# First attention: an epsilon moved into the square root's bias, and the first chunk's transposes moved between the projection tiles

### What is the reference?

```python
x = hidden_states                                   # after a layer norm without weights
q = (x @ Wq.T).reshape(b, t, H, D); k = ...; v = ...   # H = D = 16
q = layer_norm(q * gamma + beta); k = layer_norm(k * gamma + beta)   # var + 1e-5
attn = tril((q * D**-0.5) @ k.T) ** 2
o = attn @ v / (attn.sum(-1) + 1e-5)
return o @ Wo.T
```

### What does the change do?

DVE no longer adds the epsilon to the sums of squares: ACT's square root takes it as a bias, a column of the constants. One semaphore (l0_vr0) goes, and the constants' columns 80 and 81 hold the two epsilons. TensorE makes chunk 0's transposes after the projection of tile 5, before tiles 6 and 7, and ACT copies them out after the square roots of tiles 4 and 5.

```diff
@@ scalar engine
                 act.wait_ge(sem("l0_vs"), 2 * j + 2)
-                nc.scalar.activation(SD[:, r, 0:H0], VS[:, r, 0:H0], ACT.Sqrt, scale=1.0).then_inc(sem("l0_sd"), 1)
-                nc.scalar.activation(SD[:, r, H0:], VS[:, r, H0:], ACT.Sqrt, scale=1.0 / D0).then_inc(sem("l0_sd"), 1)
-            act_turned(act, 0)
+                if j == 0:
+                    act.wait_ge(sem("ld_cst"), 16)
+                nc.scalar.activation(SD[:, r, 0:H0], VS[:, r, 0:H0], ACT.Sqrt, bias=CST[:, 80:81], scale=1.0)\
+                    .then_inc(sem("l0_sd"), 1)
+                nc.scalar.activation(SD[:, r, H0:], VS[:, r, H0:], ACT.Sqrt, bias=CST[:, 81:82], scale=1.0 / D0)\
+                    .then_inc(sem("l0_sd"), 1)
+                if j == 2:
+                    act_turned(act, 0)
@@ vector engine
                     dve.wait_ge(sem("l0_csq"), tt + 1)
-                    nc.vector.reduce_sum(VS[:, tt], SQ[:, tt % 2], axis=AX.X).then_inc(sem("l0_vr0"), 1)
-                    dve.wait_ge(sem("l0_vr0"), tt + 1)
-                    nc.vector.tensor_tensor(VS[:, tt], VS[:, tt], CST[:, 80:112], ALU.add).then_inc(sem("l0_vs"), 1)
+                    nc.vector.reduce_sum(VS[:, tt], SQ[:, tt % 2], axis=AX.X).then_inc(sem("l0_vs"), 1)
@@ tensor engine
                 last.then_inc(sem("l0_qkv"), 1)
-
-            pe.wait_ge(sem("ones"), 4)
-            l0_turn(pe, 0, 0)
-            l0_turn(pe, 0, 1)
+                if tt == 5:
+                    pe.wait_ge(sem("ones"), 4)
+                    l0_turn(pe, 0, 0)
+                    l0_turn(pe, 0, 1)
+
@@ layout
-    cst[:, 80:96], cst[:, 96:112] = EPS * D0, EPS * D0
+    cst[:, 80], cst[:, 81] = EPS * D0, EPS
```

### What does the profiler show before the change?

The page is one execution under the profiler, slowest core; times in us unless marked ns, Lnnn a source line. Parts: engine busy times, 40 slices in busy tenths (PEclk is TensorE's granted clock), DMA queues, the critical chain, the costliest instruction groups (busy, mean ns, idle before and its releaser), DMA issues.

```text
span 774.8 us, 14367 instructions
## 1 busy us (share of the span) xinstructions
PE 695.8 (90%) x4838; PEld 578.7 (75%) x4838; DVE 502.5 (65%) x918; ACT 412.1 (53%) x847; POOL 344.0 (44%) x334
## 2 busy tenths in 40 slices
PE   4979996999999988999699999999999999998998
PEld 3658885679999876787487777777777777788787
DVE  4476764598887825588566666666666666645563
ACT  4235553646565334256666666666666666640440
POOL 5256643433434304478533636363636363623310
PEclk9789999999999999999799999999999999999899
DMA  4014000950000000000000000000000000210001
GB/s 152 1 65 210 3 2 13 285 152 0 0 0 0 2 0 1 0 1 1 0 15 15 15 15 14 14 14 14 14 14 14 14 14 14 97 55 1 1 0 55
DMA packets 9674, 25.07 MB, mean 32 GB/s; under 512 B 3425, under 2 KB 7137, under 8 KB 8929
## 3 DMA queue, kind: packets, MB, share of 16 engines
q1 hardware_dynamic: 9632, 24.51, 10.0%
HBM read 23.40 MB, written 1.11 MB: 32 GB/s over the span
## 4 chain that ended last, share of the span: by engine, by line
PE 60%; DVE 17%; issue 10%; ACT 9%; POOL 1%; DMA 1%; ACTq 0%; DVEq 0%; SPq 0%; POOLq 0%
PE PS L153 11%; PE PS L154 10%; PE PS L155 10%; DVE RT L933 7%; PE PS L863 4%; PE PS L874 4%; PE PS L876 3%; PE PS L845 3%; ACT P L927 2%; PE PS L850 2%; PE PS L846 2%; ACT OLO L940 2%; PE PS L597 2%; PE PS L304 2%; DVE PTL L888 1%
## 5 line engine op out<-in xcount | busy, mean ns | idle before, releaser
L927 ACT ACTIVATE P<-PS,RT 128x1024 f32<-128x1024 f32 (+7 forms) x128 | 95.0, 743 | 59.3 <-DVE RT L933 59.1
L888 DVE TENSOR_TENSOR PTL<-PS,PTH 128x512 fp32r<-128x512 f32 x192 | 103.2, 553 | 27.8 <-ACT PTH L883 25.3
L883 ACT CAST PTH<-PS 128x512 fp32r<-128x512 f32 x192 | 88.3, 479 | 50.7 <-PE PS L863 48.5
L933 DVE TENSOR_REDUCE RT<-PS 128x1 f32<-128x1024 f32 (+7 forms) x128 | 95.2, 750 | 25.6 <-PE PS L850 25.1
L863 PE MATMUL PS<-IDF,P 128*128 128x128 f32 x576 | 83.4, 276 | 12.1 <-DVE PTL L888 12.1
L874 PE MATMUL PS<-PTH,KVHL 128*128 128x512 f32 x192 | 75.3, 399 | 15.2 <-DVE PTL L888 14.6
L863 PEld LDWEIGHTS PS<-IDF,P 128*128 128x128 f32 x576 | 65.8, 140 | 25.4 <-DVE PTL L888 16.1
L845 PE MATMUL PS<-KH,QH 128*128 128x512 f32 x192 | 74.1, 386 | 7.7 <-DVE KL L1541 6.1
L850 PE MATMUL PS<-KH,QL 128*128 128x512 f32 x192 | 72.4, 377 | 0.0
L976 POOL TENSOR_TENSOR QT<-QT,RLB 128x1024 f32 (+1 forms) x8 | 24.1, 3017 | 101.9 <-DVE QT L946 101.9
L846 PE MATMUL PS<-KL,QH 128*128 128x512 f32 x192 | 67.3, 350 | 0.0
(11 more groups left out here) (269 smaller groups left out, 1848.8 us busy)
## 6 DMA issues: line engine op xcount, KB each, us to landing
RLB<-sums SPq DMA_DIRECT2D x16, 256.0 KB, 3.3
WO<-in_wo SPq DMA_DIRECT2D x1, 3072.0 KB, 28.6
UP<-in_up SPq DMA_DIRECT2D x1, 2560.0 KB, 9.1
DOWN<-in_down SPq DMA_DIRECT2D x1, 2560.0 KB, 15.3
WQN<-in_wqn SPq DMA_DIRECT2D x1, 1536.0 KB, 6.1
WV<-in_wv SPq DMA_DIRECT2D x1, 1536.0 KB, 13.9
GU<-in_gu SPq DMA_DIRECT2D x1, 1536.0 KB, 8.6
X<-in_x SPq DMA_DIRECT2D x2, 512.0 KB, 3.9
```

What stands on the lines that cost most here:

```text
L883: nc.scalar.copy(PTH[:, n % 4, group_cols(n)], pt_bank(n)).then_inc(sem("a_h"), 1)
L888: nc.vector.tensor_tensor(PTL[:, n % 4, cols], pt_bank(n), f(PTH[:, n % 4, cols]), ALU.subtract)\
L927: nc.scalar.activation(p_rows(tt)[:, 0:(tt + 1) * P], s_view(i), ACT.Exp, bias=NM[:, c:c + 1], accum_out=LS[:, c:c + 1]).then_inc(sem("a_p ...
L933: nc.vector.tensor_reduce(NM[:, c:c + 1], s_view(i), axis=AX.X, op=ALU.max, negate=True).then_inc(sem("a_m"), 1)
```

### How fast was the old version?

| | before |
|---|---|
| time, median of 3 | 774.49 us |
| profiled execution, time / span | 776.56 us / 774.8 us |
| TensorE busy | 695.8 us (90%) |
| VectorE (DVE) busy | 502.5 us (65%) |
| ScalarE (ACT) busy | 412.1 us (53%) |
| GpSimd (POOL) busy | 344.0 us (44%) |
| share of the chain that ended last | PE 60%, DVE 17%, issue 10%, ACT 9% |

### Faster or slower?

Change in run time: -0.59%.

The changed kernel takes 771.04 us (median of 8 runs, 769.29 to 773.74) where the kernel before takes 775.07 us (median of 8, 774.32 to 776.97): ratio 0.9941, 95% interval 0.9927 to 0.9955 (the two medians alone give 0.9948). It is faster, by 4.0 us at the medians and 3.5 to 5.7 us by the interval.

The account below looks back on a forecast made before the run. DVE's late chain, not TensorE, was taken as the limit where the change acts. An earlier state (2.8 us) plus a possibly held clock (up to 2.7 us, partly lost again) made 3.7 us: 770.8 us, range 769.2 to 772.7 us.

Parts of the forecast that it names:

- Main cause: DVE's chain before chunk 0 is late through the small epsilon add: 0.19 us alone, 3.31 us while GpSimd forms key features.
- The path: From projection to chunk 0's state: tile 5's rows near 45.4 us, not 49.8; state near 52.1, not 54.90; 2.8 us won.
- The feared other side: Transposes between tiles wait for rows held by GpSimd, clock falls, tiles 6 and 7 run half speed: 776.3 us; slower 0.04.
- The clock: Over the remaining 2.5 us standstill before the state, full clock may hold, giving up to 2.7 us more, part lost again.
- Its upper bound of 2.7 us: Most that a held clock would give in state, transposes and features behind the standstill: 2.7 us.
- the feared meeting of DVE's query features with GpSimd's key features: In chunk 2, DVE's query features would now meet GpSimd's key features, losing part of the clock's gain; no separate size.
- The moved transposes: Chunk 0's copied transposes are ready before the projection ends; TensorE goes straight on to scores, ending at 49.6 us.

### Why was the prediction right, and where its sum was off?

**Main cause: shown.** The time came from a DVE add of 32 elements a partition, tile 4's, that waited for GpSimd. An add took 0.19 us alone, but 3.39 us in tile 2 and 3.31 us in tile 4 while GpSimd formed key features (3.68 us), and it ended with them (46.72 and 46.68 us). With the epsilon put into the square root's bias and nothing else changed, the kernel took 770.51 us where the kernel before took 775.46 (ratio 0.9938, interval 0.9916 to 0.9960), the same as the full change (0.9941, interval 0.9927 to 0.9955). With the adds kept and GpSimd's second key features moved behind tile 7, tile 4's add fell to 0.19 us and the kernel took 771.90 us (0.9961, interval 0.9933 to 0.9989). So it was the meeting and not the add. Of the two meetings, tile 4's was enough: in that run tile 2's add still waited 3.50 us, and yet chunk 0's state started as early as without any add (9.94 and 9.90 us after tile 5's square, 13.05 in the kernel before). What freeing tile 2's add alone would give was not run.

The add's own work was worth nothing. Where it met nobody, the way from the start of tile 7's reduction to the reciprocal of tiles 6 and 7 took 1.32 us before (50.51 to 51.83) and 1.28 us after (47.00 to 48.28): the bias makes a root 0.32 us instead of 0.23, and the two roots together eat what the 0.19 us add gave. (The Trainium skill, page "ScalarE: Activation LUTs", section "What ACT_TABLE_LOAD costs", gives about 93 ns for a bias that is read from a column; the trace agrees, with 0.09 us.) For the pair of tiles 4 and 5, from first reduction to reciprocal, it was 5.27 us before (42.70 to 47.97) and 2.11 us after (39.39 to 41.50).

The Trainium skill, page "SBUF — State Buffer", section "Who interferes with whom", says that a DVE instruction with two SBUF inputs contends with a GpSimd instruction that reads SBUF, that one with at most one SBUF input (outside the faster two-port modes) does not, and that the ports they share are an exclusive lock. The trace agrees: the add has two inputs in SBUF and waited 3.1 us; the reduction (0.68 us), the reciprocal (0.55) and the rows, whose other input is in PSUM (1.22), took the same beside key features as without.

**The path: right.** The prediction said that tile 5's normalised rows would come 4.4 us earlier, that TensorE would go straight from the projection to scores, and that the state would then wait for tile 7's rows, 2.8 us earlier than before. Counted from the start of tile 5's square on ACT, which the change does not move but which was 2.19 us earlier in the profiled execution by chance of the clock, tile 5's rows ended 7.99 us later before and 3.72 us later after, a gain of 4.27 us; the state started 13.05 and 10.56 us later, a gain of 2.49 us. The feared other side, moved transposes that wait for rows while the clock falls, did not come: they started at 39.39 us without a wait, and the clock stayed at 1.00 until the projection ended.

**The clock: mis-sized.** About 0.9 us net was credited to a clock that might hold over the shorter standstill, because in the longer one before it was still at full speed 2.5 us in. It did not hold: TensorE stood from 47.40 us, and the granted clock was 0.78 on average from 49 to 50 us and 0.50 from 50.10 us; between the levels 1.00 and 0.50 that puts the fall at about 49.6 us, 2.2 us in. So how long it held in one trace did not carry over to the other. The state took 1.83 us as before, and from the state's start to the end of chunk 1's features it was 7.66 us against 7.87. That term measured 0.2 us. Its upper bound of 2.7 us was sound: with 22 transposes whose results nobody reads put into the standstill the clock stayed at 1.00 and that stretch shrank by 2.52 us, of which the feared meeting of DVE's query features with GpSimd's key features took 0.64 us back. In the changed kernel itself the two did not meet: the query features took 2.16 us from 57.92 us, behind the key features' end at 56.52 us.

**The moved transposes: credited, worth nothing.** With them alone the kernel took 773.74 us (ratio 0.9976, interval 0.9947 to 1.0006), and the second state sum (DVE's add of the second chunk's state to the running one) came no earlier (24.12 us after tile 5's square, 24.06 before). Beside the bias they put their 1.04 us ahead of tiles 6 and 7, whose rows the state waits for: it starts at 10.56 us with them and at 9.90 without, and the second state sum at 21.36 and 19.60 (part of the latter is the clock: without them the state still ran at 1.00 and took 1.03 us). In the times, 771.04 and 770.51 us, this difference does not show.

**The sum.** 3.7 us was forecast. The aligned traces show 2.70 us at the second state sum, and 3.0 to the end. The times show 4.0 us (3.5 to 5.7). What lies between is not explained by these two traces; single executions of the kernel before spread over 9 us (771.09 to 780.34), so a pair of traces cannot settle it. That 770.8 us came within 0.3 us of the measured 771.04 us is therefore in part luck: by the traces the path gave about what was forecast, and the clock 0.7 us less.

### What carries over to other kernels?

A tiny DVE operation whose duration equals a GpSimd operation's rest is a wait that is booked as busy time; look for one whose operands both lie in SBUF, and fold it into another engine's instruction or move GpSimd's work. Before moving work on the engine that idles, ask which later input its next step will wait for: filling the gap with transposes delayed that very input. Align two traces at a mark ahead of the change before subtracting them.

### What did the runs show that was not expected?

TensorE's clock comes back at different moments in executions of the same instructions. Ahead of the change, from 22 to 26 us, the mean granted clock was 0.50 in the trace before, 0.54 in the changed kernel's and 1.00 with the bias alone. That moved tile 5's square from 41.78 to 37.97 us, as much as the change itself wins. Of 31 executions of the kernel before, the slowest (780.34 us) had the lowest mean clock over the whole span, 0.958, and the fastest (771.09 us) 0.979; how much of this spread comes from that one stretch was not measured.

A standstill that ends at full clock can be followed by half clock all the same. With the bias alone TensorE stood 2.05 us, ran at 1.00 for the next 2.13 us, and the clock fell to half in the 0.87 us of waiting for DVE's copy of the state that came next; whether the first standstill had a part in the fall was not tried:

```profile
46.77:48.90 2.13, 2.13 (x64) 1.00 0.48 115
48.90:49.30 0.40, 0.00 (x0) 0.97 0.00 0
49.30:49.70 0.40, 0.00 (x0) 0.50 0.46 102
```

The wait goes both ways: GpSimd's copy behind the rows takes 0.40 us alone and 2.27 us while DVE forms query features, in both kernels; here the changed one:

```profile
37.32 2.15 DVE L419 TENSOR_TENSOR FQ<-YX 128x1920 f32<-128x1920 f32 x1
37.47 2.27 POOL L424 COPY YX<-YX 128x224 f32<-128x224 f32 x1 [0.15 <-DVE YX L1469]
```
